# Another order of steps for every engine in the six local-attention layers of a fused transformer kernel

## The diff under test

Only the numbers of the table TIMES change. No step is added or taken away, and no instruction, semaphore wait, buffer or tile size changes; the times of the weight pieces stay as they are. What changes is the order in which each engine issues its steps, and with TensorE's order which PSUM bank each step gets. For instance, around the second tile's transposes of the probabilities and the gated blocks, TensorE had "ga 0, ga 1, chunk 6, probT 6, values 3, qk 1, ga 2, ga 3, probT 7, ga 4" and now has "qk 1, chunk 6, ga 0, values 3, ga 1, probT 6, probT 7, ga 2, ga 3, ga 4"; scores 1 of a pair came before its probT 0 and now comes after probT 1 and the next xT; on VectorE scores 3 came before project 0 and now comes between project 0 and stats 0.

```diff
--- before.py
+++ after.py
@@ -1439,51 +1439,51 @@
 
 TIMES = {
     "PE": {
-        "chunk": [-119, 141, 362, 401, 555, 602, 676, 1222, 1449, 1464, 1601, 1797],
-        "qk": [626, 722, 996, 1168, 1742, 1779, 2022, 2023],
-        "scores": [1368, 1491, 2187, 2556],
-        "probT": [1586, 1620, 1809, 1855, 2561, 2565, 2684, 2790],
-        "values": [1838, 1973, 2041, 2686, 3094, 3304],
-        "oT": [2175, 2377, 3361, 3362],
-        "project": [2519, 3490],
-        "xT": [-317],
-        "xnT": [4067],
-        "ga": [4654, 4675, 4735, 4788, 4832, 5343],
-        "ffn": [5747, 6398],
+        "chunk": [-51, -5, 93, 285, 418, 583, 635, 1012, 1191, 1465, 1650, 1816],
+        "qk": [537, 599, 1135, 1167, 1837, 1854, 1995, 2089],
+        "scores": [1237, 1794, 2271, 2522],
+        "probT": [1697, 1713, 1948, 1976, 2493, 2548, 2925, 2928],
+        "values": [1885, 2021, 2126, 2848, 3025, 3171],
+        "oT": [2260, 2379, 3372, 3392],
+        "project": [2471, 3475],
+        "xT": [-240],
+        "xnT": [4226],
+        "ga": [4686, 4849, 4988, 4989, 4993, 5186],
+        "ffn": [5884, 6241],
     },
     "ACT": {
-        "chunk": [18, 178, 328, 360, 579, 814, 930, 1250, 1421, 1468, 1714, 1912],
-        "qk": [767, 945, 1108, 1176, 1747, 1853, 2071, 2086],
-        "exp": [1495, 1496, 1805, 1806, 2430, 2431, 2695, 2696],
-        "probT": [1651, 1667, 1928, 1971, 2517, 2532, 2831, 3066],
-        "oT": [2194, 2304, 3311, 3374],
-        "xT": [-270],
-        "xnT": [4132],
-        "ga": [4753, 4884, 4999, 5051, 5162, 5297],
+        "chunk": [21, 70, 280, 460, 651, 775, 841, 1188, 1343, 1468, 1640, 1782],
+        "qk": [710, 791, 1233, 1249, 1798, 1813, 2086, 2174],
+        "exp": [1504, 1505, 1866, 1867, 2514, 2515, 2804, 2805],
+        "probT": [1656, 1671, 1954, 1971, 2605, 2729, 3032, 3047],
+        "oT": [2355, 2415, 3362, 3422],
+        "xT": [-311],
+        "xnT": [4202],
+        "ga": [4895, 4943, 5000, 5098, 5146, 5280],
     },
     "DVE": {
-        "chunk": [77, 232, 385, 428, 975, 1296, 1466, 1521],
-        "squares": [232, 428, 1296, 1521],
-        "norm": [473, 823, 1528, 1878],
-        "scores": [1358, 1635, 2241, 2501],
-        "values": [1955, 2055, 2115, 3093, 3204, 3269],
-        "project": [2700, 3589],
-        "stats": [2816, 3793],
-        "xn": [2870, 3948],
-        "xT": [-216],
-        "xnT": [4191],
-        "ga": [4829, 4912, 5020, 5153, 5183, 5318],
-        "ffn": [5839, 6453],
+        "chunk": [94, 147, 326, 506, 910, 1233, 1426, 1514],
+        "squares": [147, 506, 1233, 1514],
+        "norm": [418, 772, 1459, 1808],
+        "scores": [1402, 1732, 2398, 2698],
+        "values": [1933, 2139, 2158, 3016, 3221, 3296],
+        "project": [2586, 3594],
+        "stats": [2771, 3826],
+        "xn": [2883, 4048],
+        "xT": [-254],
+        "xnT": [4282],
+        "ga": [4980, 4997, 5021, 5119, 5166, 5304],
+        "ffn": [5911, 6345],
     },
     "POOL": {
-        "rot": [77, 232, 385, 428, 975, 1296, 1466, 1521],
-        "add": [159, 312, 541, 609, 1046, 1367, 1596, 1664],
-        "pow": [328, 529, 1377, 1616],
-        "rstd": [2845, 3896],
+        "rot": [94, 147, 326, 506, 910, 1233, 1426, 1514],
+        "add": [161, 215, 472, 586, 967, 1291, 1528, 1623],
+        "pow": [280, 656, 1343, 1693],
+        "rstd": [2843, 4009],
     },
     "SP": {
-        "v_mix": [1269, 2115],
-        "xs": [2723, 3699],
+        "v_mix": [1292, 2158],
+        "xs": [2675, 3730],
     },
 }
 
```

## The computation

```python
def attn_layer(x, Wqkv, qs, ksc, Wo):
    b, n, _ = x.shape
    qkv = x @ Wqkv
    q, k, v = jnp.split(qkv, 3, -1)
    sh = lambda t: t.reshape(b, n, HEADS, DIM_HEAD).transpose(0, 2, 1, 3)
    q, k, v = (sh(q), sh(k), sh(v))
    q = l2norm(q) * qs
    k = l2norm(k) * ksc
...
    q = q * cos * scale + rotate_half(q) * sin * scale
    inv = 1.0 / scale
    k = k * cos * inv + rotate_half(k) * sin * inv
    out = local_attention(q, k, v)      # each window sees itself and the one before
    out = out.transpose(0, 2, 1, 3).reshape(b, n, INNER)
    return out @ Wo

def ffn_layer(x, g, bln, W1, b1, W2, b2):
    mu = x.mean(-1, keepdims=True)
    var = ((x - mu) ** 2).mean(-1, keepdims=True)
    xn = (x - mu) / jnp.sqrt(var + 1e-05) * g + bln
    hg = xn @ W1 + b1
    a, gate = jnp.split(hg, 2, -1)
    return a * jax.nn.gelu(gate, approximate=False) @ W2 + b2

for i in range(DEPTH):
    x = attn_layer(shift_tokens(x), Wqkv[i], q_scale[i], k_scale[i], Wo[i]) + x
    x = ffn_layer(shift_tokens(x), ln_g[i], ln_b[i], W1[i], b1[i], W2[i], b2[i]) + x
```

## The kernel as it stood

| | |
|---|---|
| median of 3 runs | 4282.23 us (4275.98 to 4282.73) |
| profiled execution, its own time | 4280.85 us |
| its span in the trace | 4279.1 us |
| busy: TensorE (PE) | 3824.9 us, 89% |
| busy: weight loads of TensorE (PEld, overlap PE) | 3123.7 us, 73% |
| busy: VectorE (DVE) | 2650.7 us, 62% |
| busy: ScalarE (ACT) | 2045.9 us, 48% |
| busy: GpSimd (POOL) | 1877.1 us, 44% |
| mean granted clock of TensorE | 0.931 |

### One profiled run, no edit

The page is one execution under the profiler, slowest core; times in us unless marked ns, Lnnn a source line. Parts: engine busy times, 40 slices in busy tenths (PEclk is TensorE's granted clock), DMA queues, the critical chain, the costliest instruction groups (busy, mean ns, idle before and its releaser), DMA issues. The chain is left out here.

```text
span 4279.1 us, 88046 instructions
## 1 busy us (share of the span) xinstructions
PE 3824.9 (89%) x34412; PEld 3123.7 (73%) x34412; DVE 2650.7 (62%) x5056; ACT 2045.9 (48%) x3751; POOL 1877.1 (44%) x1647
## 2 busy tenths in 40 slices
PE   5885898299963799999999999999999999999996
PEld 2654454288852688888888888888888888788885
DVE  2536654644455676677667766767667766766663
ACT  0332455022211555556555655555556555655552
POOL 0000222000002665666665665656656656666561
PEclk9887787599975899999999999999999999999998
DMA  2000000000000200021002100111002100211001
GB/s 87 1 0 11 1 1 1 21 26 33 0 12 33 69 24 24 20 67 44 19 23 57 53 24 22 38 50 40 23 24 64 43 22 24 58 42 31 23 19 54
DMA packets 101724, 131.02 MB, mean 31 GB/s; under 512 B 28492, under 2 KB 73838, under 8 KB 100718
## 3 DMA queue, kind: packets, MB, share of 16 engines
q1 hardware_dynamic: 100830, 121.79, 10.3%
q10 hardware_dynamic: 528, 4.19, 0.2%
HBM read 63.76 MB, written 4.19 MB: 16 GB/s over the span
## 5 line engine op out<-in xcount | busy, mean ns | idle before, releaser
L1965 POOL TENSOR_TENSOR l_norm<-l_norm,l_minus_half 128x16 f32<-128x16 f32 x192 | 600.8, 3129 | 38.5 <-DVE l_norm L2014 27.1
L1746 PE MATMUL psum<-l_wq_hi,l_xT_hi 128*128 128x512 f32 x1152 | 509.8, 443 | 16.3 <-DVE l_xT_lo L1996 13.7
L1962 POOL TENSOR_TENSOR l_qr<-l_qr,l_rot 128x512 f32<-128x512 f32 x384 | 503.8, 1318 | 44.2 <-DVE l_qr L2005 23.1
L1956 POOL TENSOR_TENSOR l_rot<-l_raw,l_turn 128x256 f32<-128x256 f32 x384 | 286.0, 745 | 519.6 <-ACT l_raw L1887 494.4
L1748 PE MATMUL psum<-l_wq_hi,l_xT_lo 128*128 128x512 f32 x1152 | 457.8, 397 | 0.0
L1747 PE MATMUL psum<-l_wq_lo,l_xT_hi 128*128 128x512 f32 x1152 | 456.2, 396 | 0.0
L1910 ACT COPY l_probT<-psum 128x512 f32<-128x512 f32 x384 | 220.8, 589 | 437.1 <-PE psum L1789 437.0
L1886 ACT ACTIVATE l_sq<-psum 128x512 f32<-128x512 f32 x384 | 229.5, 598 | 300.8 <-PE psum L1748 288.4
L1819 PE MATMUL psum<-l_wo,l_oT 128*128 128x256 f32 x1536 | 347.1, 379 | 0.8 <-ACT l_oT L1915 0.8
L1838 PE MATMUL psum<-l_y_hi,l_w_hi 128*128 128x256 f32 x1056 | 316.7, 300 | 25.9 <-DVE l_h L2072 25.9
L1819 PEld LDWEIGHTS psum<-l_wo,l_oT 128*128 128x128 f32 x1536 | 291.3, 190 | 44.5 <-ACT l_oT L1915 1.0
(11 more groups left out here) (295 smaller groups left out, 9246.3 us busy)
## 6 DMA issues: line engine op xcount, KB each, us to landing
l_v_even<-l_v_odd SPq DMA_DIRECT2D x168, 264.0 KB, 3.7
l_stage<-L_ffn_Wqkv SPq DMA_DIRECT2D x72, 256.0 KB, 3.1
ex_w<-L_ffn_w SPq DMA_DIRECT2D x16, 512.0 KB, 5.0
l_wo<-L_ffn_Wo SPq DMA_DIRECT2D x6, 1024.0 KB, 5.3
l_xs<-x_all SPq DMA_DIRECT2D x96, 64.0 KB
l_xs<-x_all SPq DMA_DIRECT2D x96, 63.5 KB
xa_wkv<-L_xattn_Wkv ACTq DMA_DIRECT2D x1, 4096.0 KB
l_stage<-L_ffn_W SPq DMA_DIRECT2D x12, 341.0 KB, 4.2
```

The costliest lines, as they stand in the source:

```text
L1746: nc.tensor.matmul(dst, xT_tile(xT_hi, d, t), wq_hi[:, d, cut], start=(d == 0), stop=False)
L1956: nc.gpsimd.tensor_tensor(r3[:, :, 0:HALF], q3[:, :, HALF:DH], sn[:, :, 0:HALF].to_broadcast([P, 8, HALF]), ALU.mult)
L1962: nc.gpsimd.tensor_tensor(qr[:, n % 4], qr[:, n % 4], rot[:, n % 2], ALU.add).then_inc(add_done, 1)
L1965: nc.gpsimd.tensor_tensor(norm[:, n % 4], norm[:, n % 4], minus_half[:], ALU.pow).then_inc(pow_done, 1)
```

## Timing with the edit

Run time went down by 1.2%.

| | before | after |
|---|---|---|
| median | 4282.40 us (4275.98 to 4282.73, 4 runs) | 4228.25 us (4225.05 to 4231.44, 4 runs) |
| profiled execution, its own time | 4280.85 us | 4227.22 us |
| its span in the trace | 4279.1 us | 4225.5 us |
| TensorE busy | 3824.9 us | 3809.9 us |

The ratio of after to before is 0.9877, 95% interval 0.986 to 0.9894: 54 us less. The prediction was 4260 us with a range from 4238 us, so the direction held and the size did not: the gain is about two and a half times the forecast.

The account below looks back on a forecast made before the run. TensorE was taken to bound the local layers, so only its idle time could return: 4282 - 25 (gated blocks' wait) + 3 (new waits at scores 1) = 4260 us, 8 times in 10 between 4238 and 4288 us.

Parts of the forecast that it names:

- What bounds the stage: Local layers, about 1430 to 4200 us: TensorE bounds, busy 491 to 492 of 500 us; order returns only its idle time.
- Which wait goes, and by what: Gated blocks' wait for VectorE, late at the statistics, goes nearly whole with project's adding first and scores under the DMA.
- more TensorE steps between blocks that share a bank: On TensorE, more steps between gated blocks sharing a bank help remove their wait, within the same -25 us.
- The size of this wait: Gated blocks waiting for VectorE to free their bank: about 0.54 us once a pair, 25.9 us in all; forecast about -25 us.
- the ceiling: TensorE's idle time in the local layers: about 47 us over 2750 us, or about 49 us in the named waits.
- The layer changes: Waits before transposes of the probabilities, 14.9 us, on ScalarE as layers change and weight pieces pass; left as they are.
- New waits at scores 1: Short new waits at scores 1, late in the new order while VectorE has it early: some 3 us lost.
- The other side: VectorE at scores 1 late with next input's low half or qk 6's norm: 0.8 us a pair, +38 us; slower chance 0.14.

## Afterwards

### Why the direction was right and the size wrong

**The main cause.** In the kernel before, VectorE added project 0 (the first tile's attention output) to x behind the four operations of scores 3 (the pair's last scores step), and the copy by DMA that hangs on this add came 5.5 us later. VectorE stood idle at the layer norm's statistics that need the copy, and behind them in its order was the gated step that gives back a bank of PSUM, the memory that TensorE writes to. Gated block 3 on TensorE (the fourth of a pair's six) waited for that bank in 46 of the 48 pairs of tiles. With the add alone moved ahead of scores 3 the kernel took 4238.15 us against 4280.6, 42.5 us or 78% of the 54 us of the whole change. With the add left late and only the statistics moved behind norm 1 and the gated step it took 4241.13 us against 4283.39, 42.3 us less. With the whole new order and only the add put back late it took 4396.85 us, 168.6 us more than with the add early: gated block 3 then waited some 2 us a pair, about 104 us, and most of another 54 us came from matmuls at a granted clock of 0.50 behind 37 of these 46 waits.

**What bounds the stage: right.** The prediction said that TensorE bounds the local layers and that an order can give back only its idle time. Counted from start to start, TensorE's intervals without waiting sum to about 2770 us before and 2771 after, an estimate, and with no such wait left a pair took 57.34 us in TensorE's old order and 57.37 in the new one; the gain is waiting that went.

**Which wait goes, and by what: right.** It named gated blocks waiting for VectorE, VectorE standing at the statistics, and scores 3 put under the copy. It also named more TensorE steps between blocks that share a bank; that was not needed, as VectorE's one number took the wait away with TensorE's order unchanged. How long VectorE stands it read too low: its 152.2 us in 2000, or 4.5 us a pair, is one row of two, and with the other it is 246.1 us, about 7 us a pair; after the change it is 65.0 us.

**The size of this wait: wrong.** This is the term that was mis-sized: forecast -25 us, measured -38. The prediction took the profile's column of idle time, 25.9 us. A record of these matmuls lasts 0.28 us, but the next one starts 0.12 us after it when nothing waits. So the first 0.16 us of every wait lie under the record of the matmul before and count as busy, and the first matmul after it is followed 0.10 us later than otherwise. One wait with 0.52 us in the column cost 0.78 us between starts; 46 of them and one of 1.1 us before a gated block 4 are 38 us, and the time from pair to pair fell by just that, from 58.13 to 57.34 us, once the add was early. The same reading set the ceiling too low: 47 to 49 us were said to be all that TensorE could give back, while its waits by intervals sum to 101 us before, 31 of them before 1500 us, and 46 after. TensorE's busy time itself fell by 15 us with the same instructions. The Trainium skill says of TensorE in Perfetto Trace Analysis, section Tensor Engine Instruction (MATMUL, LD_WEIGHTS), that the reported end is estimated from the instruction's size and that its profile time is "a model, not a measurement". The trace is in keeping with that: with starts 0.12 us apart under records of 0.28 us, the end of a record is not when the next matmul can start.

**The start: left out.** No term stood for it, and the prediction let the layers begin at about 1430 us, where the trace has their first transpose at 1381.9. The waits up to 1500 us fell from 30.6 to 18.8 us. From the first transpose to the first gated block it took 134.6 us before, 129.3 with the add alone early and 123.7 with the whole change, so the early add brought about 5 us of it. Which steps brought the rest was not isolated.

**The layer changes: said to stay, and they changed.** The prediction left the waits before the transposes of the probabilities as they were; they went from 14.9 to 0.7 us. In their place a chunk waits for ScalarE's copy of v at each of the five layer changes, 10.3 us in the idle column. With the rest of such waits the balance is 29.4 to 22.2 us, so about 7 us of gain that were not counted. The weight pieces kept their times, but what stands beside them in ScalarE's order did not, and the prediction took the first for the second. That this is the reason is argued only.

**New waits at scores 1: not seen.** The prediction counted +3 us, with scores 1 late on TensorE and early on VectorE. VectorE does stand at scores more (174.0 us in 2000, from 53.2), but no new wait of TensorE of 0.1 us or more follows from it: small waits went from 3.4 to 4.8 us and the intervals without waiting rose by 1.1 us. That this comes near +3 is luck. The other side, a new wait in each pair and 4298 us, did not come, though the runs show how near it is: one number of the new table put back costs 168.6 us, and half of the tables without the other half takes 4459 or 4524 us. So the 32 us between the forecast gain of 22 us and the measured 54 are 13 at the gated blocks, 12 at the start and 7 at the layer changes and the end.

### What to carry to other kernels

When one engine bounds a stage and its steps wait at a shared ring of buffers, look at the engine that frees the buffer and at the step it stands at: a step that waits for a DMA holds up all that is behind it. Put either the step that starts the DMA earlier, or the waiting step behind the one that frees the buffer; each alone was worth 42 us here, with one number. Price a wait on TensorE by the distance between starts, with and without the wait, not by the idle column, which left out 0.26 us of each wait here: it showed 0.52 of 0.78 us. Look at the granted clock behind a wait as well, as a wait of 2 us here was mostly followed by matmuls at half speed. And treat engine orders as one set: taken half and half they cost 4 to 6%.

### What the runs showed of the hardware

A wait on TensorE costs more than its record of idle time: 0.68 us between starts beyond the usual 0.12, and 0.10 us more to the next start, where the record says 0.52. For the waits of about 2 us in the new order with the add late it was as much again, 2.13 us beyond the usual 0.12 and 0.10 to the next start (medians), where the records say 1.98 on average. Over the whole kernel 54 us less time showed as 38.6 us less idle and 15.0 us less busy on TensorE, at the same 34412 matmuls and a mean granted clock of 1.00 from 1550 to 4150 us in both traces.

A lower clock stood behind most of the longer waits. In the kernel with the add put back late, 37 of 46 waits of about 2 us before gated block 3 were followed by a granted clock of 0.50 (1.2 GHz), with matmuls of 128x256 starting 0.21 us apart in place of 0.12. A pair took 61.1 us where the clock fell and 59.6 where it did not. Behind the 46 waits of about 0.5 us before gated block 3 in the kernel before, the clock stayed at 1.00.
